# Causal attention: a pair's rows and weights brought by transfers, all turned probabilities copied by ACT, and a new order on four engines

**Trace summary.** One profiled execution on the slowest core, in us unless ns is written; L12 is line 12 of the kernel. 1 busy time (PEld: TensorE's weight loads), 2 busy tenths in 40 slices (PEclk: granted clock), 3 DMA queues, 4 the chain that ended last, 5 costly groups with the idle time before them and its releaser, 6 DMA issues. The chain is left out here.

```text
span 1930.7 us, 49261 instructions
## 1 busy us (share of the span) xinstructions
PE 1788.7 (93%) x15940; PEld 1329.9 (69%) x15941; DVE 1467.6 (76%) x3546; ACT 1170.2 (61%) x3365; POOL 389.0 (20%) x671
## 2 busy tenths in 40 slices
PE   4989999999679999999999999999999999979997
PEld 2437777777556777777777777777777777767776
DVE  5984777777868888888888888888888888844445
ACT  1114888888436676666766666766667666733441
POOL 2121222212311112112112121121121121101552
PEclk9995999999769999999999999999999999989998
DMA  2007000000200000000000000000000000031224
GB/s 61 1 0 105 2 0 0 0 0 0 77 22 7 10 9 7 7 8 8 6 8 8 8 6 8 8 8 6 8 8 7 7 8 6 3 94 33 76 65 146
DMA packets 69461, 41.15 MB, mean 21 GB/s; under 512 B 14233, under 2 KB 66082, under 8 KB 69410
## 3 DMA queue, kind: packets, MB, share of 16 engines
q1 hardware_dynamic: 65058, 31.47, 6.6%
q0 software_dynamic: 4352, 9.05, 1.3%
HBM read 22.25 MB, written 18.25 MB: 21 GB/s over the span
## 5 line engine op out<-in xcount | busy, mean ns | idle before, releaser
L1333 DVE TENSOR_REDUCE smin<-psum 128x1 f32<-128x768 f32 (+7 forms) x512 | 368.6, 751 | 113.1 <-PE psum L1157 109.9
L1449 ACT ACTIVATE prob_long<-psum,smin 128x1024 f32<-128x1024 f32 (+3 forms) x256 | 243.7, 953 | 143.9 <-DVE smin L1333 143.7
L1173 PE MATMUL psum<-ident,prob_long 128*128 128x128 f32 x1664 | 237.3, 278 | 10.6 <-ACT probT_short L1458 9.3
L659 ACT ACTIVATE prob<-psum,smin 128x128 f32<-128x128 f32 x512 | 182.7, 385 | 89.8 <-DVE smin L608 89.8
L1173 PEld LDWEIGHTS psum<-ident,prob_long 128*128 128x128 f32 x1664 | 185.6, 141 | 40.0 <-issue 32.5
L1342 DVE TENSOR_SCALAR prob_long<-prob_long,recip 128x1024 f32<-128x1024 f32 (+3 forms) x256 | 206.0, 805 | 9.1
L1191 PE MATMUL psum<-probT_long,v 128*64 128x256 f32 (+1 forms) x1792 | 207.8, 371 | 0.0
L1458 ACT ACTIVATE probT_long<-psum 128x512 f32<-128x512 f32 x256 | 152.4, 595 | 82.5 <-PE psum L1173 82.3
L806 POOL CAST ws<-wkh 128x128 fp32r<-128x128 f32 x33 | 9.7, 295 | 888.4 <-PE psum L1088 888.4
L1191 PEld LDWEIGHTS psum<-probT_long,v 128*64 128x64 f32 x1792 | 121.8, 136 | 62.0 <-issue 16.2
L1154 PE MATMUL psum<-kh,qh 64*128 64x512 f32 (+3 forms) x768 | 157.2, 405 | 6.8 <-issue 3.3
(11 more groups left out here) (254 smaller groups left out, 3791.0 us busy)
## 6 DMA issues: line engine op xcount, KB each, us to landing
rows_of_slots<-zero SPq DMA_DIRECT2D x9, 528.0 KB, 7.9
xg<-rows_of_slots SPq DMA_DIRECT2D x18, 264.0 KB
rows<-rows_of_tokens SPq DMA_DIRECT2D x64, 64.0 KB, 1.9
yg<-results_of_tokens SPq DMA_DIRECT2D x16, 256.0 KB, 4.2
rows_of_tokens<-xn SPq DMA_DIRECT2D x8, 256.0 KB, 2.3
out_x<-x SPq DMA_DIRECT2D x8, 256.0 KB, 3.0
results_of_tokens<-ys,dest POOLq DMA_INDIRECT x72
rows_of_slots<-rows,slot POOLq DMA_INDIRECT x64, 2.4
```

Source lines behind the costliest of these rows:

```text
L659: last = nc.scalar.activation(prob[:, h, :], bS[g % 2][:, (h % Q4) * P:(h % Q4 + 1) * P], ACT.Exp, bias=smin[:, h:h + 1], scale=-1.0, accu ...
L1173: last = nc.tensor.transpose(bank[:, (k - first) * P:(k - first + 1) * P], prob[j % 2][:, h, k * P:(k + 1) * P], core.ident[:])
L1333: nc.vector.tensor_reduce(smin[:, j, h:h + 1], logit_bank(j, h)[:, 0:n], AX.X, ALU.min).then_inc(smin_ready, 1)
L1449: nc.scalar.activation(prob[j % 2][:, h, 0:n], logit_bank(j, h)[:, 0:n], ACT.Exp, bias=smin[:, j, h:h + 1], scale=-1.0, accum_out=sums[:, ...
```

**Old kernel.**

| what | value |
|---|---|
| median of three runs | 1931.98 us |
| the profiled execution, and its span | 1932.46 us, 1930.7 us |
| busy over the span: PE, DVE, ACT, POOL | 93%, 76%, 61%, 20% |
| busy in 1000 to 1100 us: PE, DVE, ACT, POOL | 96.81, 82.77, 67.70, 17.92 us |
| granted clock of PE in that stretch | 1.00 |
| exponentials of 1024 columns in 700 to 1500 us | 46, two a step, so 34.8 us a step |
| DVE copies of 512, 384, 256, 128 columns (two of each a step) | 685, 557, 420, 283 ns |
| ACT copies of the same widths | 595, 490, 378, 272 ns |

**Computes.**

```python
xn = _layernorm(x)                                   # (4, 1024, 128)
q = jnp.einsum('bsd,hqd->bhsq', xn, w_q)             # 16 heads of 64
k = jnp.einsum('bsd,hqd->bhsq', xn, w_k)
v = jnp.einsum('bsd,hvd->bhsv', xn, w_v)
scores = jnp.einsum('bhsq,bhtq->bhst', q, k)
masked = jnp.where(jnp.triu(jnp.ones((s, s), bool), k=1), -jnp.inf, scores)
weights = jax.nn.softmax(masked / jnp.sqrt(64.), axis=-1)
out = jnp.einsum('bhst,bhtv->bhsv', weights, v)
cat = out.transpose(0, 2, 1, 3).reshape(b, s, -1)
y = jnp.einsum('bsf,df->bsd', cat, w_o)              # added to x
```

**Patch.** The normalised rows are kept turned in full precision in a new tile (`xT`) by the stage before, and the four parts of the weights lie side by side in one tile (`wqk`). The staging becomes two transfers from SBUF to SBUF, issued by SyncE after the last projection, 256 KB of weights and 512 KB of rows; GpSimd no longer computes anything for it. The copies of fifth to eighth key tiles move from DVE to ACT, with one semaphore for all pieces. The order of each of PE, DVE and ACT is made anew; the operations of PE and their number stay.

```diff
-def emit_stage(nc, m, batch, pair):
-    for n, w in enumerate((m.wkh, m.wkl, m.wqh, m.wql)):
-        nc.gpsimd.tensor_copy(m.ws[:, n, :], w[:, bass.ds(pair, 1), :].rearrange("p a q -> p (a q)"))
-    cols = bass.ds(batch * S, S)
-    return nc.gpsimd.tensor_tensor(m.xs[:], m.xh[:, cols].bitcast(F32), m.xl[:, cols].bitcast(F32), ALU.add)
+def emit_stage(nc, eng, m, batch, pair, staged):
+    eng.dma_start(m.ws[:].bitcast(F32), m.wqk[:, bass.ds(pair, 1), :, :].rearrange("p a n q -> p (a n) q").bitcast(F32)).then_inc(staged, 16)
+    eng.dma_start(m.xs[:], m.xT[:, bass.ds(batch * S, S)]).then_inc(staged, 16)
...
@@ sync
-            for it in range(NT - 2):
-                sp.wait_ge(lo_ready, 4 * it + 6)
-                fetch(it + 2)
+            for it in range(N):
+                sp.wait_ge(proj_done, 6 * (it + 1))
+                emit_stage(nc, sp, m, batch_of(nxt(it)), pair_of(nxt(it)), staged)
+                if it + 2 < NT:
+                    fetch(it + 2)
@@ gpsimd
                 pool.wait_ge(proj_done, 6 * (it + 1))
-                emit_stage(nc, m, batch_of(nxt(it)), pair_of(nxt(it))).then_inc(staged, 1)
@@ tensor, step
                 if here:
                     logits(it, u, 0)
+                if earlier:
+                    turn(it - 1, 1 - u, 6, 1, 0)
+                    turn(it - 1, 1 - u, 6, 1, 1)
+                if here:
                     project(it, u, 0)
...
+                    project(it, u, 1)
                     turn(it, u, 0, 0, 0)
+                    logits(it, u, 2)
                     turn(it, u, 0, 0, 1)
-                    logits(it, u, 2)
...
-                    project(it, u, 4)
                     logits(it, u, 6)
+                    turn(it, u, 4, 1, 0)
+                    project(it, u, 5)
+                    turn(it, u, 4, 1, 1)
                     values(it, u, 0, 1)
-                    turn(it, u, 4, 1, 0)
-                    turn(it, u, 4, 1, 1)
-                    project(it, u, 5)
                     logits(it, u, 7)
@@ vector
-            def evict(it, u, j, h):
-                qt = UNITS[j]
-                dve.wait_ge(pT_done, NPC * it + piece(j, h, 1) + 1)
-                after(dve, o_done, 4 * it + values_before(j))
-                nc.vector.tensor_copy(probT[1][:, h, HB:qt + 1, qt % 2, :],
-                                      turned_bank(j, h, 1)[:, 0:(qt + 1 - HB) * P].rearrange("p (k q) -> p k q", q=P)).then_inc(pT_dve, 1)
@@ scalar
+            def evict(it, u, j, h, c):
+                first, end = tiles(j, c)
+                act.wait_ge(pT_done, NPC * it + piece(j, h, c) + 1)
                 after(act, o_done, 4 * it + values_before(j))
...
             def step(it, u, here=True, earlier=True):
-                if earlier:
-                    exp(it - 1, 1 - u, 7, 0)
-                    evict(it - 1, 1 - u, 5, 1)
-                    evict(it - 1, 1 - u, 6, 0)
-                    exp(it - 1, 1 - u, 7, 1)
-                    keep_output(it - 1, 1 - u, 0)
-                    evict(it - 1, 1 - u, 6, 1)
                 if here:
+                    high(it, u, 0)
                     exp(it, u, 0, 0)
...
+                    exp(it, u, 7, 0)
+                    evict(it, u, 5, 1, 0)
+                    exp(it, u, 7, 1)
+                    keep_output(it, u, 0)
+                    evict(it, u, 6, 0, 0)
+                    evict(it, u, 6, 0, 1)
+                    evict(it, u, 6, 1, 0)
+                    evict(it, u, 6, 1, 1)
```

More of the change, by code:

```diff
@@ L822, in norm1_router @@
         xn = sb("xn1", [P, NT, C])
-        xs = sb("xs1", [P, 2, CH * P])
         wraw = sb("wraw", [P, 2, H1 // 2, P])
@@ L828, in norm1_router @@
         (w_in, wraw_in, w_other, w_scaled, w_high, w_low, pool_own, own, norm_done, turned, xs_ready, xh_out, xl_out, logits_done,
-         logits_out, xn_stored) = sems(
+         logits_out, xn_stored, first_stage) = sems(
             nc, ctx, "w1_in wraw_in w_other w_scaled w_high w_low pool_own1 own1 norm_done1 turned1 xs_ready1 xh_out xl_out logits_done1 "
-            "logits_out1 xn_stored")
+            "logits_out1 xn_stored first_stage")
         parts = ((0, m.wqh, m.wql, -float(D1) ** -0.5), (1, m.wkh, m.wkl, 1.0))
@@ L848, in _ @@
                              xn[:, c * CH:(c + 1) * CH, :]).then_inc(xn_stored, 16)
+            sp.wait_ge(w_low, 2)
+            sp.wait_ge(xs_ready, S // (CH * P))
+            emit_stage(nc, sp, m, 0, 0, first_stage)
             sp.wait_ge(w_other, 2 * 16)
             sp.wait_ge(xn_stored, 16 * NC_)
+            sp.wait_ge(first_stage, 2 * 16)
         @block.gpsimd
@@ L876, in _ @@
             pool.wait_ge(w_low, 2)
-            pool.wait_ge(xl_out, S // (CH * P))
-            emit_stage(nc, m, 0, 0)
         @block.vector
@@ L889, in low_part @@
                 cols = slice(it * (CH * P), (it + 1) * (CH * P))
-                nc.vector.tensor_tensor(m.xl[:, cols], xs[:, it % 2, :], m.xh[:, cols].bitcast(F32), ALU.subtract).then_inc(xl_out, 1)
+                nc.vector.tensor_tensor(m.xl[:, cols], m.xT[:, cols], m.xh[:, cols].bitcast(F32), ALU.subtract).then_inc(xl_out, 1)
             def choose(it):
@@ L923, in step @@
                 act.wait_ge(turned, it + 1)
-                after(act, logits_done, it - 1)
-                after(act, xl_out, it - 1)
-                nc.scalar.activation(xs[:, u, :], bT[u][:], ACT.Copy).then_inc(xs_ready, 1)
+                nc.scalar.activation(m.xT[:, bass.ds(it * (CH * P), CH * P)], bT[u][:], ACT.Copy).then_inc(xs_ready, 1)
                 nc.scalar.activation(m.xh[:, bass.ds(it * (CH * P), CH * P)], bT[u][:], ACT.Copy).then_inc(xh_out, 1)
@@ L937, in route @@
                 for t in range(CH):
-                    last = nc.tensor.matmul(bG[it % 2][:, t * E:(t + 1) * E], xs[:, it % 2, t * P:(t + 1) * P], rw[:], start=True, stop=True)
+                    last = nc.tensor.matmul(bG[it % 2][:, t * E:(t + 1) * E], m.xT[:, (it * CH + t) * P:(it * CH + t + 1) * P], rw[:], start=True, stop=True)
                 last.then_inc(logits_done, 1)
@@ L986, in causal_attention @@
         (staged, proj_done, hi_ready, lo_ready, v_ready, s_done, smin_ready,
-         exp_done, recip_ready, p_ready, pT_done, pT_act, pT_dve, o_done, o_out, y_done, x_done) = sems(
+         exp_done, recip_ready, p_ready, pT_done, pT_out, o_done, o_out, y_done, x_done) = sems(
             nc, ctx, "staged proj_done hi_ready lo_ready v_ready s_done smin_ready "
-            "exp_done recip_ready p_ready pT_done pT_act pT_dve o_done o_out y_done x_done")
+            "exp_done recip_ready p_ready pT_done pT_out o_done o_out y_done x_done")
         bO, bJ = core.bank[6], core.bank[7]
@@ L1043, in _ @@
             fetch(1)
-            for it in range(NT - 2):
-                sp.wait_ge(lo_ready, 4 * it + 6)
-                fetch(it + 2)
+            for it in range(N):
[3 more added lines that the diff above has]
+                    fetch(it + 2)
+            sp.wait_ge(staged, 32 * N)
         @block.gpsimd
@@ L1107, in project @@
                 if n == 0:
-                    pe.wait_ge(staged, it + 1)
+                    pe.wait_ge(staged, 32 * (it + 1))
                 if n == 0:
@@ L1163, in turn @@
                 pe.wait_ge(p_ready, 2 * UN * it + 2 * j + h + 1)
[L1164 to L1169, removed]
+                after(pe, pT_out, NPC * it + i - 1)
                 first, end = tiles(j, c)
@@ L1181, in values @@
                     pe.wait_ge(v_ready, 2 * it + 2)
-                    pe.wait_ge(pT_act, 2 * UN * it + 2 * LAST[n] + 2)
-                    if qt >= HB:
-                        pe.wait_ge(pT_dve, UN * it + LAST[n] + 2)
+                    pe.wait_ge(pT_out, NPC * it + piece(LAST[n], 1, 1 if qt >= HB else 0) + 1)
                     after(pe, o_out, 4 * it + n)
@@ L1202, in step @@
                     turn(it - 1, 1 - u, 7, 0, 0)
+                    values(it - 1, 1 - u, 2, 0)
                     turn(it - 1, 1 - u, 7, 1, 0)
-                    values(it - 1, 1 - u, 2, 0)
                 if here:
@@ L1220, in step @@
                     turn(it, u, 1, 1, 0)
-                    project(it, u, 1)
                     turn(it, u, 2, 0, 0)
+                    project(it, u, 2)
                     turn(it, u, 2, 0, 1)
+                    turn(it, u, 2, 1, 0)
                     logits(it, u, 4)
-                    turn(it, u, 2, 1, 0)
                     turn(it, u, 2, 1, 1)
-                    project(it, u, 2)
                     turn(it, u, 3, 0, 0)
+                    project(it, u, 3)
                     values(it, u, 3, 0)
-                    project(it, u, 3)
                     logits(it, u, 5)
                     turn(it, u, 3, 1, 0)
+                    project(it, u, 4)
+                    turn(it, u, 4, 0, 0)
                     values(it, u, 3, 1)
-                    turn(it, u, 4, 0, 0)
                     turn(it, u, 4, 0, 1)
-                    project(it, u, 4)
```

(100 more changed lines are left out.)

**Outcome.** Change in run time: -0.92%.

The kernel takes 1913.61 us (median of four runs, 1912.38 to 1917.79) against 1932.33 us: a ratio of 0.9908, 95% interval 0.9884 to 0.9932, 18.7 us less.

The account below looks back on a forecast made before the run. The prediction took PE, busy 96.81 of 100 us, to set the pace. It took 22 us off 1932.33 us for PE's removed wait and nothing for the rest, giving 1910 us, range 1888 to 1934 us.

Parts of the forecast that it names:

- The mechanism: In every pair, GpSimd's 2.35 us rebuild makes DVE's scaling 1.25 us late; PE waits 0.76 us before the second output product.
- Its size: Transfers remove PE's wait before the second output product: about 0.7 us a pair over 31 pairs, 22 us.
- the 35 us that the prediction took from PE's busy share: With PE busy 96.81 of 100 us and all matmuls kept, at most 3.2% of 32 pairs can be won.
- The start of the stage: At the start of the stage the engines' shares were to hardly move; nothing was taken off for it.
- 34.8 us a step: Time of one pair in the kernel before, used over 32 pairs to bound the gain at about 35 us.
- the copies' move from DVE to ACT mostly balances: Moving four widths of copies frees 3.9 us a pair on DVE and puts 3.5 us on ACT; both have room.
- The load that the prediction added up for ACT: With the copies moved, ACT stands near 27.6 of 34.8 us a pair, with room left.
- the new order might win the remaining 0.4 us a step: New order may win some of 0.4 us a pair; ACT's key-product copy before the first exponential may cost as much.
- The transfers in time: Staging of 768 KB a pair lands in some 5 to 7 us, within about 9 us of PE's other work.

**Why the prediction was right, and where its terms were off.**

The main cause of the measured 18.7 us is that GpSimd no longer rebuilds the batch's rows. With the transfers alone, in the old order and with DVE's copies, the kernel took 1896.3 us against 1931.3, a gain of 35 us; with the rows still rebuilt by GpSimd but only once a batch, every eighth step, it took 1899.8. The rest of the change gave about half of that back.

- **The mechanism was right.** The prediction was that the rebuild (2.35 us) holds up a DVE scaling (1.80 us in place of 0.55), that DVE's addition into x comes late by this, and that PE waits for it once a step. In the kernel with a rebuild in every eighth step, the scaling took 1.80 us only beside a rebuild. With transfers alone PE's wait ahead of the output products fell from 15.8 to 0.0 us in 700 to 1500 us.
- **Its size was not.** The prediction took 0.7 us a step, 22 us, from the matmuls' idle time. That counts only from the modelled end of the matmul before. The weight load's wait was 20.0 us in 22 times, 0.91 us a step, and the step became 0.96 us shorter (35.42 to 34.46 us). That is 31 us inside the stage, close to the 35 us that the prediction took from PE's busy share as the most there is to win. The start of the stage, for which the prediction took nothing, also came earlier: 535.7 against 541.4 us with the transfers alone, 539.5 in the changed kernel; no run shows which edit ahead of the stage does that. It had counted 34.8 us a step where the kernel before takes 35.2 and 35.5 us by turns; this changes its sum by little.
- **That the copies' move from DVE to ACT mostly balances was right.** With the copies on ACT in the old order the kernel took 1899.5 us, 3.2 us more than with transfers alone, once twenty small instructions ahead of the stage had moved ACT's loop. (The load that the prediction added up for ACT, 27.6 us a step, comes to 27.0 from its own numbers; in the changed kernel it was 26.5.) Without them it took 1945.7 us, because ACT stood still for 3.05 us at each turn of its loop, with 58 instruction packets in 800 us against 3. The changed kernel's order puts the loop where this does not happen; the prediction had not thought of it.
- **That the new order might win the remaining 0.4 us a step failed.** The prediction gave it as much chance to cost the same, and took nothing for it. It costs 14 us: 1913.6 us against 1899.5 with the old order and all else alike save the twenty instructions, a step of 34.8 in place of 34.4 us. In the trace PE's weight loads wait 35.0 us in 800 for ACT's copies of turned banks, against 18.1 with the old order and all copies on ACT, and 10.2 us for DVE's addition, which there has no wait. That these waits are the cost is read from the trace and not shown. Moving two sets of logits on PE removed one such wait (0.49 us) but made another (0.60 us), and gave 1939.6 us; turning the last pieces of a pair ahead of the next pair's first logits gave 1924.0.
- **The transfers in time was right.** They landed in 2.3 and 3.1 us, for 256 and 512 KB, some 4 us before the first product that waits for them. The forecast had been 5 to 7 us, within 9 us of other work of PE; that work took 7.7 us, so 5 to 7 would have been closer than it seemed.

The predicted 1910 us and the measured 1913.6 are close by luck: a term too small by 13 us (22 in place of 35) and terms taken as nothing, 17 us in all (14 for the new order, 3 for the copies), nearly cancel.

**What to carry to other kernels.**

Look for the instruction whose twin is quick: one DVE scaling of 1.80 us beside one of 0.55 pointed to 31 us. One part of a bundled change can be the whole gain, so try each part alone. Price a wait of PE at its weight load, not at the matmul's row: here 0.91 us a step against 0.72, for 0.96 us won. When an engine's loop of several hundred instructions idles at its turn with nothing named as releaser, compare the instruction queue's packets before blaming the work: its place in the stream may be all that is wrong. And read the whole order that an edit leaves: one that parted three turned pieces at one place put three together at another.

**What the runs showed of the hardware.**

- With none, ten and twenty small instructions ahead of a loop of 333 on ACT the kernel took 1945.7, 1987.6 and 1899.5 us. The instruction queue's packets in 800 us were 58, 55 and 3. ACT stood still at each turn of the loop for 3.05 us with none, for 3.05 and another 1.2 to 1.4 us with ten, and not at all with twenty.
- With ten, PE's granted clock was 1.00 before each of these gaps and 0.50, the 1.2 GHz level, late in it and behind it (1067.1 to 1073.8 us, where PE had stood idle for 4.50 us up to 1069.4). With none it fell so at four of the 14 gaps.
- A DVE scaling that starts within a GpSimd addition of 2.35 to 2.47 us is held to its end: 1.80 us and 2.48 us for 0.55 us of work.
- Even where GpSimd does no rebuild, one of the two 640-column scalings of a step took 0.67 us in place of 0.55 in the kernel with the new transfers and nothing else changed, while GpSimd worked on its scatter of rows (1.02 us from 1031.22, the scaling at 1031.86).
- A transfer of 512 KB from SBUF to SBUF in rows of 4 KB landed in 3.1 us, where 512 KB from HBM beside three others took 5.0.
